# One product for the inputs of the small units, spread by DMA, and one unit pass in eight on GpSimd

## The diff under test

The input weights of all 64 inputs are repeated twice and stand in one product. ScalarE copies it to SBUF, and the SyncE queue writes a tile with two halves, each half of the 64 inputs twice over the partitions, in four transfers of 64x512 (512 KB in all per group). Seven unit passes read it on ScalarE. The eighth runs on GpSimd as max(w s, -b), which is relu(w s + b) - b; the missing b goes, multiplied by the picked weights, into a row that ScalarE adds when it copies the sums. The copies of the high half of stage D's input move from ScalarE to GpSimd. The unit biases are computed first on VectorE. The instruction order of all engines is changed throughout; a few lines of SyncE's and GpSimd's are shown.

```diff
-        s_ps = [bank(KB), bank(KS)]
+        s_ps = bank(KS)
+        urow_ps = bank(KG, P, 1)[96:128, :]
+        sB, spread = two("sB", [P, GC]), two("spread", [P, 2, GC])
+        urow, neg_b1 = sb("urow", [P, 1]), sb("neg_b1", [P, 1])

+        NA, LASTC = NU - 1, NU - 1
+        def passes_done(eng, g):
+            if g >= 0:
+                eng.wait_ge(B["u"], NA * (g + 1))
+                eng.wait_ge(B["uP"], g + 1)
+        def spread_ready(eng, g):
+            if g >= 0:
+                eng.wait_ge(spread_sem[g % 2], 64 * (g // 2 + 1))

 # SyncE
+            def spread_units(g):
+                sp.wait_ge(B["s"], g + 1)
+                passes_done(sp, g - 2)
+                for be in range(2):
+                    for c in range(2):
+                        sp.dma_start(spread[g % 2][64 * c:64 * c + 64, be, :], sB[g % 2][64 * be:64 * be + 64, :]).then_inc(spread_sem[g % 2], 16)
 ...
             load_x(7)
+            spread_units(0)
+            spread_units(1)
+            spread_units(2)
+            spread_units(3)
+            spread_units(4)
+            spread_units(5)
+            spread_units(6)
             turn_halves(0)
             turn_halves(1)
+            spread_units(7)
             turn_halves(2)

 # GpSimd
+            def high_half(g):
+                pool.wait_ge(Dd["xn"], g + 1)
+                turned_ready(pool, g - 2)
+                pool.tensor_copy(halves[g % 2][:, 0, :], xnD[g % 2][:, :]).then_inc(Dd["hi"], 1)
+            def negative_bias():
+                pool.memset(urow[:, :], 0.0).then_inc(S0["urow0"], 1)
+                pool.wait_ge(S0["b1s"], 2)
+                pool.tensor_scalar(neg_b1[:, :], b1_s[:, LASTC:NU], -1.0, None, ALU.mult).then_inc(S0["negb"], 1)
+            def last_unit(g):
+                if g == 0:
+                    pool.wait_ge(S0["negb"], 1)
+                spread_ready(pool, g)
+                need(pool, B["sum"], 2 * g)
+                pool.tensor_scalar(u[:, LASTC, :], spread[g % 2][:, 1, :], col(C_U1 + LASTC), neg_b1[:, 0:1], ALU.mult, ALU.max).then_inc(B["uP"], 1)
 ...
             rstd(A, nA, 6)
-            normalise(A, pA, rsA, aA, 3)
+            last_unit(0)
+            rstd(B, nB, 2)
             rstd(A, nA, 7)
+            normalise(A, pA, rsA, aA, 4)
+            last_unit(1)
             add_bout(2)

 # ScalarE
+            def unit_inputs(g):
+                act.wait_ge(B["s_mm"], g + 1)
+                spread_ready(act, g - 2)
+                act.activation(sB[g % 2][:, :], s_ps, ACT.Copy).then_inc(B["s"], 1)
             def units(g, i):
                 ...
-                act.wait_ge(B["s_mm"], g + 1)
+                spread_ready(act, g)
-                act.activation(u[:, c, :], s_ps[be], ACT.Relu, bias=b1_s[:, c:c + 1], scale=col(C_U1 + c)).then_inc(B["u"], 1)
+                act.activation(u[:, c, :], spread[g % 2][:, be, :], ACT.Relu, bias=b1_s[:, c:c + 1], scale=col(C_U1 + c)).then_inc(B["u"], 1)
             def unit_sums(g):
-                act.activation(accB[g % 2][:, :], g_ps, ACT.Copy).then_inc(B["acc"], 1)
+                act.activation(accB[g % 2][:, :], g_ps, ACT.Identity, bias=urow[:, 0:1]).then_inc(B["acc"], 1)
-            def high_half(g):
-                act.wait_ge(Dd["xn"], g + 1)
-                turned_ready(act, g - 2)
-                act.activation(halves[g % 2][:, 0, :], xnD[g % 2][:, :], ACT.Copy).then_inc(Dd["hi"], 1)

 # TensorE
             def xT_B(g):
-                need(pe, B["u"], NU * g)
+                need(pe, B["xT"], g)
             def inner(g):
-                need(pe, B["u"], NU * g)
-                for be in range(2):
-                    last = pe.matmul(s_ps[be], win[:, be, :], xTB[g % 2][:, :], start=True, stop=True, skip_group_check=True)
-                last.then_inc(B["s_mm"], 1)
+                need(pe, B["s"], g)
+                pe.matmul(s_ps, win, xTB[g % 2][:, :], start=True, stop=True, skip_group_check=True).then_inc(B["s_mm"], 1)
             def sum_units(g, r):
-                pe.wait_ge(B["u"], NU * g + 4 * (r + 1))
+                if r == 0:
+                    pe.wait_ge(B["u"], NA * g + 4)
+                else:
+                    passes_done(pe, g)
```

More of the change, by code:

```diff
@@ L182, in xattn_ffn_stack @@
         stored = sem("stored")
+        spread_sem = [sem(f"spread{i}") for i in range(2)]
         turned_sem = [sem(f"turned{i}") for i in range(2)]
         S0 = {n: sem(f"s_{n}") for n in
-              "id0 ident const one_col bo_mm bo2 simkey rkey_mm rkey cw2_mm cw2 wkq_mm wkq_sum wkq_mean wkq proj_mm proj val_mm val b1s "
+              "id0 ident const one_col urow0 negb urow bo_mm bo2 simkey rkey_mm rkey cw2_mm cw2 wkq_mm wkq_sum wkq_mean wkq proj_mm proj val_mm val b1s "
               "absum absum_mm upper lower lt fc_q pj_q pj_v wsum_mm wsum wc ob ob_cp".split()}
@@ L386, in _ @@
             rstd(A, nA, 2)
+            rstd(A, nA, 3)
             normalise(A, pA, rsA, aA, 1)
-            rstd(A, nA, 3)
-            add_bout(0)
             rstd(B, nB, 0)
             normalise(A, pA, rsA, aA, 2)
+            add_bout(0)
+            rstd(A, nA, 4)
+            rstd(B, nB, 1)
+            rstd(A, nA, 5)
             add_bout(1)
-            rstd(B, nB, 1)
-            rstd(A, nA, 4)
-            rstd(A, nA, 5)
+            normalise(A, pA, rsA, aA, 3)
             rstd(A, nA, 6)
-            normalise(A, pA, rsA, aA, 3)
+            last_unit(0)
@@ L398, in _ @@
+            rstd(B, nB, 2)
             rstd(A, nA, 7)
+            normalise(A, pA, rsA, aA, 4)
+            last_unit(1)
             add_bout(2)
             rstd(C, nC, 0)
-            normalise(A, pA, rsA, aA, 4)
-            rstd(B, nB, 2)
+            rstd(B, nB, 3)
+            normalise(A, pA, rsA, aA, 5)
             normalise(C, pC, rsC, aC, 0)
-            rstd(B, nB, 3)
+            rstd(B, nB, 4)
+            last_unit(2)
             add_bout(3)
             rstd(C, nC, 1)
+            normalise(A, pA, rsA, aA, 6)
@@ L407, in _ @@
+            normalise(C, pC, rsC, aC, 1)
+            last_unit(3)
             weights_below(0)
+            add_bout(4)
+            rstd(B, nB, 5)
             weights_below(1)
-            normalise(A, pA, rsA, aA, 5)
             rstd(Dd, nD, 0)
-            normalise(C, pC, rsC, aC, 1)
-            add_bout(4)
-            rstd(B, nB, 4)
             rstd(C, nC, 2)
-            normalise(A, pA, rsA, aA, 6)
+            rstd(Dd, nD, 1)
             normalise(C, pC, rsC, aC, 2)
-            rstd(Dd, nD, 1)
@@ L418, in _ @@
-            rstd(B, nB, 5)
+            last_unit(4)
+            normalise(A, pA, rsA, aA, 7)
             add_bout(5)
+            rstd(B, nB, 6)
             rstd(C, nC, 3)
-            normalise(A, pA, rsA, aA, 7)
+            last_unit(5)
             normalise(C, pC, rsC, aC, 3)
+            high_half(0)
+            high_half(1)
+            add_bout(6)
+            rstd(C, nC, 4)
+            rstd(B, nB, 7)
             rstd(Dd, nD, 2)
-            rstd(B, nB, 6)
-            rstd(C, nC, 4)
+            last_unit(6)
@@ L426, in _ @@
             normalise(C, pC, rsC, aC, 4)
[L427 to L430, removed]
+            high_half(2)
+            add_out_bias(0)
             rstd(C, nC, 5)
             add_squares_23(0)
+            add_out_bias(1)
             normalise(C, pC, rsC, aC, 5)
+            rstd(Dd, nD, 3)
+            add_bout(7)
+            last_unit(7)
+            rstd(C, nC, 6)
             rstd(Dd, nD, 4)
-            add_out_bias(0)
@@ L436, in _ @@
-            rstd(C, nC, 6)
             rstd_hidden(0)
+            high_half(3)
             normalise(C, pC, rsC, aC, 6)
-            add_out_bias(1)
+            add_out_bias(2)
+            high_half(4)
+            rstd(Dd, nD, 5)
             rstd(C, nC, 7)
@@ L442, in _ @@
             normalise(C, pC, rsC, aC, 7)
-            rstd(Dd, nD, 5)
-            add_out_bias(2)
+            high_half(5)
+            rstd(Dd, nD, 6)
+            add_squares_23(2)
             rstd_hidden(1)
-            add_squares_23(2)
-            rstd(Dd, nD, 6)
+            high_half(6)
             add_squares_23(3)
@@ L601, in _ @@
             units(0, 2)
+            evac_xT(A, xTA_ps(4), xTA, 4)
             units(0, 3)
+            evac_aT(A, aTA_ps(3), aTA, 3)
+            unit_inputs(1)
             units(0, 4)
@@ L621, in _ @@
             units(1, 4)
+            evac_xT(A, xTA_ps(5), xTA, 5)
+            evac_xT(B, xTB_ps, xTB, 2)
+            evac_xT(C, xTC_ps, xTC, 0)
             units(1, 5)
+            evac_aT(A, aTA_ps(4), aTA, 4)
+            unit_inputs(2)
+            exps_A(5)
             units(1, 6)
-            units(1, 7)
-            evac_xT(A, xTA_ps(5), xTA, 5)
             exps_C(0)
-            evac_xT(B, xTB_ps, xTB, 2)
-            evac_aT(A, aTA_ps(4), aTA, 4)
+            units(2, 0)
             unit_sums(1)
-            exps_A(5)
+            batch_exps(5)
             evac_aT(C, aTC_ps, aTC, 0)
-            units(2, 0)
```

(275 more changed lines are left out.)

442 lines of the change are left out of this document (185 added, 257 removed).

## What the kernel has to compute

```python
s = jnp.einsum('btd,dm->btm', x, Win) + bin_          # m = 64
h = jax.nn.relu(s[..., None] * W1 + b1)               # 16 units for each m
g = jnp.einsum('btmh,mh->btm', h, W2) + b2
out = jnp.einsum('btm,md->btd', g, Wout) + bout
x = x + out
```

## The kernel as it stood

| | us |
|---|---|
| time, median of 3 | 181.79 |
| the profiled execution's own time | 181.93 |
| its span | 180.0 |
| TensorE busy | 172.5 |
| VectorE busy | 151.0 |
| ScalarE busy | 139.7 |
| GpSimd busy | 96.1 |

### Its profile

The page is one execution under the profiler, slowest core; times in us unless marked ns, Lnnn a source line. Parts: engine busy times, 40 slices in busy tenths (PEclk is TensorE's granted clock), DMA queues, the critical chain, the costliest instruction groups (busy, mean ns, idle before and its releaser), DMA issues.

```text
span 180.0 us, 4340 instructions
## 1 busy us (share of the span) xinstructions
PE 172.5 (96%) x1355; PEld 130.8 (73%) x1355; DVE 151.0 (84%) x621; ACT 139.7 (78%) x342; POOL 96.1 (53%) x128
## 2 busy tenths in 40 slices
PE   6989999999999999999899999999999999999993
PEld 5768798769767966768659577678359687777692
DVE  1588999997896987987997969978899897988784
ACT  0648264795898967979999989998999998796800
POOL 2223354643724494537314535857443789697492
PEclk9999999999999999999999999999999999999999
DMA  5994000000000000000003012000313305432113
GB/s 147 336 378 164 4 0 0 5 0 2 4 0 2 4 2 0 2 4 0 0 4 60 0 26 38 0 0 2 58 62 58 62 0 120 117 82 59 38 59 119
DMA packets 14278, 9.07 MB, mean 50 GB/s; under 512 B 9008, under 2 KB 13232, under 8 KB 14256
## 3 DMA queue, kind: packets, MB, share of 16 engines
q1 hardware_dynamic: 14112, 8.78, 17.0%
q10 hardware_dynamic: 144, 0.02, 0.1%
HBM read 4.60 MB, written 2.10 MB: 37 GB/s over the span
## 4 chain that ended last, share of the span: by engine, by line
PE 64%; ACT 15%; issue 8%; POOL 6%; DVE 5%; DVEq 0%; ACTq 0%; POOLq 0%
PE ps L1648 9%; PE ps L1486 6%; PE ps L1413 6%; PE ps L1497 5%; PE ps L1449 3%; ACT u L544 3%; ACT gel L561 3%; PE ps L1475 3%; PE ps L1476 3%; PE ps L1504 3%; PE ps L1460 2%; PE ps L1567 2%; ACT pC L524 2%; PE ps L1600 2%; PE ps L1601 2%
## 5 line engine op out<-in xcount | busy, mean ns | idle before, releaser
L544 ACT ACTIVATE u<-ps,b_s,cols 128x512 f32<-128x512 f32 x64 | 45.4, 789 | 3.4 <-PE ps L1486 3.3
L1648 PEld LDWEIGHTS ps<-wc,gel 128*128 128x128 f32 x256 | 30.7, 191 | 2.5 <-issue 1.3
L1648 PE MATMUL ps<-wc,gel 128*128 128x129 f32 x256 | 32.1, 276 | 0.0
L561 ACT ACTIVATE gel<-ps 128x512 f32<-128x512 f32 x32 | 18.5, 601 | 2.1 <-PE ps L1601 2.0
L342 POOL TENSOR_TENSOR aC<-pC,rsC 128x256 f32<-128x256 f32 x8 | 5.4, 670 | 20.0 <-DVE rsC L850 20.0
L1497 PE MATMUL ps<-u,pack 128*32 128x512 f32 x128 | 15.9, 601 | 0.0
L1486 PE MATMUL ps<-xTB,pack 128*128 128x512 f32 x32 | 15.5, 606 | 0.0
L566 ACT ACTIVATE sq<-gel 128x512 f32<-128x512 f32 x24 | 14.5, 638 | 0.2
L351 POOL TENSOR_TENSOR xb<-X,bout 128x512 f32<-128x512 f32 x8 | 10.2, 1278 | 6.6 <-DVE X L905 5.3
L514 ACT ACTIVATE pA<-simA,mxA 128x64 f32<-128x64 f32 x32 | 10.7, 341 | 3.7 <-DVE mxA L834 3.5
L364 POOL TENSOR_TENSOR rsE<-vc,neg_half 128x4 f32<-128x4 f32 x8 | 9.9, 1246 | 5.4 <-DVE vc L1039 5.2
(11 more groups left out here) (167 smaller groups left out, 469.9 us busy)
## 6 DMA issues: line engine op xcount, KB each, us to landing
X<-in_x SPq DMA_DIRECT2D x8, 256.0 KB, 6.6
out<-X SPq DMA_DIRECT2D x7, 256.0 KB, 2.3
cT<-in_ctxT SPq DMA_DIRECT2D x2, 256.0 KB, 4.3
CTX<-in_ctx SPq DMA_DIRECT2D x2, 256.0 KB, 5.8
pack<-in_pack SPq DMA_DIRECT2D x1, 448.0 KB, 6.2
wqv<-in_wqv SPq DMA_DIRECT2D x1, 256.0 KB, 4.5
wfc<-in_wfc SPq DMA_DIRECT2D x1, 256.0 KB, 6.4
wpj<-in_wpj SPq DMA_DIRECT2D x1, 256.0 KB, 6.4
```

What stands on the lines that cost most here:

```text
L544: act.activation(u[:, c, :], s_ps[be], ACT.Relu, bias=b1_s[:, c:c + 1], scale=col(C_U1 + c)).then_inc(B["u"], 1)
L561: act.activation(gel[g % 2][:, c, :], bank((KP, KQ)[c % 2]), ACT.Gelu).then_inc(Dd["gel"], 1)
L1648: last = pe.matmul(o_pair[pair_of(g)][:, k // 2, k % 2, :], gel[g % 2][:, c, k * P:(k + 1) * P], wc[:, c, :], start=c == 0, stop=c == HC - ...
```

## A guess before measuring

TensorE was taken to bound the kernel, with ScalarE also needing to lose work. All 7.7 us of product off 181.8 gave 174.1 us; with 1 to 2 us back for waits, 175.5 us, range 173.0 to 180.5.

## Timing with the edit

Slower: a run takes 2.6% more time than it did.

The changed kernel takes 186.58 us, the median of five runs (185.63 to 191.05); the kernel before takes 181.64 us, the median of five. The ratio is 1.026, with a 95% interval of 1.021 to 1.032: 2.6% slower.

The account below looks back on a forecast made before the run.

Parts of the forecast that it names:

- TensorE bounds the kernel: Where the change acts, TensorE, busy 172.46 of 180.00 us, sets the time; one product less takes 7.7 us off.
- the prediction's other premise: From 90 to 120 us TensorE and ScalarE are both nearly full, so both must lose work for the end to move.
- ScalarE's sum: ScalarE loses eight unit passes (6.3 us) and eight high-half copies (5.1), gains eight PSUM copies (4.9): 6.5 us less.
- The prediction's estimate: Spread of 512 KB per group through the SyncE queue: 2 to 3.5 us of latency, most of it hidden.
- GpSimd's load: GpSimd takes unit passes of some 1.55 us each and the copies: 20 to 23 us on top of 96.11.
- The other side that the prediction named: Spread and GpSimd's passes delay rstd in most groups, about 1.2 us in each of eight: about 183.5 us; slower 0.13.

## Afterwards

### Why the prediction was wrong

Forecast were 175.5 us, with a range of 173.0 to 180.5 us and 0.83 for faster. Measured were 186.58 us against 181.64 us, 2.6% more.

**The step that failed: "TensorE bounds the kernel", so its saved work comes off the end.** The prediction read TensorE's 172.46 of 180.00 us busy as the bound, took 7.7 us of product off and expected most of them at the end. The size was nearly right, 15.5 to 8.5 us of busy time. The worth was not: with one product instead of two as the only change, read straight out of PSUM, the kernel took 179.84 us against 181.44 us. That is 1.6 us for 7 us of work. With a pass of ScalarE left out as well it took 179.73 us, and with that pass alone left out 181.41 us. So the prediction's other premise, that the end moves when TensorE and ScalarE both lose work, failed with it. The instruction orders are fixed and VectorE, ScalarE and GpSimd carry 151, 140 and 96 us of the same 180; when TensorE is done sooner it stands at the next semaphore. In the kernel with both cuts it is busy for 5.8 us less and idle for 4.0 us more, with 2.3 us in waits for GpSimd's scaled softmax rows, for which it had waited 0.2 us. What the prediction left out is the chain through the other two engines: from VectorE's statistics by GpSimd's rstd, its comparison of weights (3.11 us at 63.73 us, which the prediction used only as a price) and its scaling to TensorE. It ran from 60.97 to 69.81 us before and, with both cuts, from 60.22 to 69.04 us: three groups had lost a product by then, and 0.8 us had come of it. Nor would the chain that ended last have priced the cut: six of the eight pairs of products stood in it, 11.2 us, so half of that, 5.6 us, seemed to be on it.

The Trainium skill, in "Perfetto Trace Analysis", section "Identifying the Most-Contended Engine", says that the busy share of matmuls is not a good measure of how close TensorE is to its roofline, as pipelined instructions look smaller in a trace, and that the share of peak arithmetic and the busy share of weight loads should be read instead. The share of weight loads was 73% before, 130.8 of 180 us, against 96% for the matmuls. The traces agree in that the 96% did not price the product; no run here shows that the 73% would have.

**The main cause: alone the saved product gains 1.6 us, and what it takes to have it costs 6.7 us, four times that.** In steps of medians, each against its neighbour:

- One product instead of two, for whose passes the next transposes no longer wait, all else as before: -1.6 us (181.44 to 179.84).
- The copy to SBUF, from which ScalarE's passes read, in the old order and with no spread: +4.1 us (179.84 to 183.94). ScalarE's busy time is 145.5 us instead of 139.7, it is full, 9.97 of 10 us, from 80 to 110 us, and its unit passes are 11.1% of the chain that ended last, against 3.6% with the product alone. TensorE's waits for what ScalarE writes of the softmax stages A and C rise from 1.0 to 3.1 us. A part is clock: the median of the mean clocks is 0.990 against 0.997. Whether the copy costs by its work on ScalarE or by the step that it puts between product and passes was not separated.
- The new order, with the high half on GpSimd, still no spread and no pass on GpSimd: +3.3 us by the medians (183.94 to 187.24), +1.3 us by the ratios (1.014 to 1.021).
- Spread and GpSimd's pass put back: -0.7 us by the medians (187.24 to 186.58), +0.9 us by the ratios (1.021 to 1.026).

The ratios to the kernel before have intervals of 0.3 to 1.3% to either side. The first two steps are clear of them, and so is the sum of the last three; the last two steps are not, each for itself. The new order did not pay for itself, but that it costs is shown only for its clock, below.

**The clock was not in the prediction.** TensorE sits idle for 0.52 us at 14.0 us in the new order, and its granted clock falls from 1.00 to 0.50 (2.4 to 1.2 GHz) at 17.4 us; before, it worked through that stretch at 1.00. With three matmuls of filler in that one gap the clock stayed at 1.00 until after a 2.3 us wait near 128 us, and the time fell from 186.58 to 184.65 us. So this gap was worth about 1.9 of the 4.9 us of loss. All half-clock stretches together can be worth no more than the span times the missing clock, as half clock costs only where TensorE is waited for: by that estimate at most 3.3 us in the median of the five executions (1.7 to 7.4), so that at least 1.6 us of the loss are not clock. An idle gap by itself does not settle it: TensorE sat idle for 0.25 us just before the second fall, at 27.7 us, and the kernel with the filler has the same gap at 25.5 us and no fall. The Trainium skill, in "TensorE: Matmul & The Clock Gate", Part 1, says that a gate sets the array's clock by how busy it has been recently. The traces agree in that they show two levels only, 1.00 and 0.50, and a fall that went away when the gap was filled.

**ScalarE's sum was mis-sized.** Forecast was 6.5 us less, measured 2.7 us less (139.7 to 137.0). Eight passes fewer were priced at their mean of 789 ns, 6.3 us, and are worth 2.9 us (45.4 to 42.5). Passes overlap in the queue: 64 in 45.4 us are 709 ns each, so eight of them are 5.7 us. And the 56 that are left read from SBUF and take 759 ns each (42.5 us), 50 ns more, which puts 2.8 us back. The copy of the sums with its bias takes 688 ns instead of 607, 0.6 us in all, which the prediction had put at nothing.

**The spread was mis-sized and yet nearly without effect.** The prediction's estimate, for which it gave no row, was 2 to 3.5 us of latency, mostly hidden; in the chain it is 4.1 to 6.1 us from the end of the copy to the landing, with 1.8 us of issues. It was hidden, to within about 2 us: with the transfers left out the kernel took 187.06 us. What was not forecast is how late the passes start. With the spread, in the new order, ScalarE's unit passes begin at 43.5 us instead of 33.0 us, and still at 38.5 us where the filler keeps the clock full; ScalarE has 10.4 us of work from 20 to 45 us (14.0 us with the filler) instead of 16.2. In the old order, with spread and GpSimd's pass set in, ScalarE waited for the spread for 18.2 us and the kernel took 232.98 us, at a mean clock of 0.889; that the late start is the price of hiding the spread is argued from that, not shown.

**GpSimd's load was right by luck.** Forecast were 20 to 23 us more, measured 21.6 (96.1 to 117.7). But one pass takes 2.12 us and not 1.55, 17.0 us for eight instead of 12.4, and the eight copies take 5.9 us, where the forecast leaves 7.6 to 10.6 us for them; the two errors cancel. With the pass back on ScalarE the kernel took 187.6 us, so its place makes no difference, although the chain of the changed kernel runs through it at 130 us. The other side that the prediction named, 183.5 us by waits for spread and rstd in most groups, had the right sign and not the mechanism: without the spread, with GpSimd's pass back on ScalarE, and with both, the kernel stayed at 187.06, 187.6 and 187.24 us.

What stays open: how the new order's cost, if it has one, divides between clock and placing beyond the one gap that was filled; what the spread alone costs in the old order; and what one product without a copy would give in an order made anew for it.

### What to carry to other kernels

In a kernel with fixed orders and four engines at 50 to 96%, price a saved stretch of work by what its engine waits for next, not by its length, and not by its part of the chain that ended last: here 7 us of TensorE, of which 5.6 us seemed to be on that chain, were worth 1.6, and a pass of ScalarE nothing. Run the saving alone, in a kernel that leaves the rest out, before building the detour that pays for it: that kernel would have shown 1.6 us as what there was to win in that order, against a copy that costs 4.1. And look at the granted clock behind each idle gap on TensorE that a new order opens: filling one of 0.52 us gave 1.9 us back.

### What was not expected of the hardware

- A unit pass on GpSimd, one 128x512 input times a column and max with a column, takes 2.12 us (2.08 to 2.18), against 1.28 us for an addition of two tensors, 1.55 us for a comparison with a column and 0.74 us for a copy to f16, all of 128x512.
- SyncE takes 0.46 to 0.63 us to issue each transfer of 128 KB from SBUF to SBUF, so four of them take as long (2.4 us in the last group) as the median landing of 2.3 us; the landing reaches 4.3 us.
- The same program showed mean granted clocks of 0.961 to 0.991 in five executions, and its time went with them, 191.05 to 185.63 us. The kernel before had 1.00 in most. Already the kernel with one product instead of two, all else as before, had 0.988 to 0.991 in four of its ten.
